# The MLP's rounded high rows written by ScalarE from PSUM, in a two-part transformer kernel

**Profiler page.** The page is one execution under the profiler, slowest core; times in us unless marked ns, Lnnn a source line. Parts: engine busy times, 40 slices in busy tenths (PEclk is TensorE's granted clock), DMA queues, the critical chain, the costliest instruction groups (busy, mean ns, idle before and its releaser), DMA issues.

```text
span 2608.4 us, 65564 instructions
## 1 busy us (share of the span) xinstructions
PE 2523.3 (97%) x23520; PEld 2094.4 (80%) x23520; DVE 2143.9 (82%) x5253; ACT 1405.0 (54%) x2945; POOL 1427.1 (55%) x1406
## 2 busy tenths in 40 slices
PE   6899999999999999999998999999999999999998
PEld 4688888888888888887776788888888888888877
DVE  5798888887787788898999887888898887888875
ACT  3343344334433443344256777777776777777761
POOL 2253444443444355455576666666676766776664
PEclk8899999999999999999999999999999999999999
DMA  3100000010000010000112000000111100110001
GB/s 91 38 18 10 18 2 18 14 36 2 2 2 14 14 42 10 18 26 26 49 38 66 21 17 19 12 16 17 32 32 36 33 29 23 32 32 28 27 29 49
DMA packets 79088, 67.44 MB, mean 26 GB/s; under 512 B 15896, under 2 KB 73368, under 8 KB 78776
## 3 DMA queue, kind: packets, MB, share of 16 engines
q1 hardware_dynamic: 78776, 63.25, 8.1%
HBM read 49.18 MB, written 12.58 MB: 24 GB/s over the span
## 4 chain that ended last, share of the span: by engine, by line
PE 87%; DVE 6%; issue 3%; ACT 2%; POOL 1%; DMA 0%; SPq 0%; DVEq 0%; ACTq 0%; POOLq 0%
PE PS L276 76%; PE PS L974 4%; PE PS L936 1%; PE PS L1004 1%; PE PS L927 1%; PE PS L488 1%; PE PS L498 1%; PE PS L431 1%; PE PS L885 1%; DVE U L3159 1%; DVE PS L3567 1%; PE PS L1034 1%; DVE Z L2997 0%; ACT PR L2227 0%; DVE X L3005 0%
## 5 line engine op out<-in xcount | busy, mean ns | idle before, releaser
L2227 ACT ACTIVATE PR<-PS,SM 128x256 f32<-128x256 f32 (+1 forms) x512 | 280.7, 561 | 136.5 <-DVE SM L3572 135.9
L1913 ACT ACTIVATE FB<-PS,BC 128x512 f32<-128x512 f32 x192 | 133.5, 695 | 322.1 <-PE PS L276 174.9
L3159 DVE TENSOR_TENSOR U<-PS,CST 128x512 f32<-128x512 f32 x384 | 238.0, 681 | 37.5 <-PE PS L276 37.4
L4597 POOL TENSOR_TENSOR RL<-FB,RH 128x512 fp32r<-128x512 f32 x96 | 125.7, 1310 | 219.6 <-DVE RH L3136 219.6
L4819 POOL TENSOR_TENSOR SM<-SM,COL 128x8 f32<-128x8 f32 x128 | 224.6, 1755 | 10.7
L276 PE MATMUL PS<-W2H,RH 128*128 128x256 f32 x768 | 226.1, 294 | 2.2 <-POOL RL L4597 2.2
L3567 DVE CUSTOM_DVE_ANT_0 PS<-PS,MSK 128x256 f32<-128x256 f32 (+1 forms) x512 | 202.5, 436 | 30.5 <-PE PS L276 29.5
L276 PE MATMUL PS<-W2H,RL 128*128 128x256 f32 x768 | 215.8, 281 | 0.0
L276 PE MATMUL PS<-W2L,RH 128*128 128x256 f32 x768 | 215.7, 281 | 0.0
L4609 POOL TENSOR_TENSOR SBD<-SBD,TMP 128x256 f32<-128x256 f32 x84 | 64.8, 772 | 197.0 <-DVE TMP L3151 197.0
L276 PEld LDWEIGHTS PS<-W2H,RH 128*128 128x128 f32 x768 | 145.0, 189 | 25.0 <-issue 20.4
(11 more groups left out here) (268 smaller groups left out, 8467.4 us busy)
## 6 DMA issues: line engine op xcount, KB each, us to landing
PX<-in_L_attn_x SPq DMA_DIRECT2D x16, 512.0 KB, 3.9
TB<-in_k_rot SPq DMA_DIRECT2D x64, 128.0 KB, 2.1
SG<-in_L_attn_W SPq DMA_DIRECT2D x24, 256.0 KB, 2.8
xp_scratch<-PX SPq DMA_DIRECT2D x8, 512.0 KB, 2.9
xs_scratch<-X SPq DMA_DIRECT2D x64, 64.0 KB, 1.5
ZS<-xs_scratch SPq DMA_DIRECT2D x16, 256.0 KB, 2.8
GG<-xp_scratch SPq DMA_DIRECT2D x7, 512.0 KB, 3.7
out<-GG SPq DMA_DIRECT2D x7, 512.0 KB, 2.9
```

The costliest lines, as they stand in the source:

```text
L1913: e.activation(FB[:, hb % 2, :], PS[:, 5, :], ACT.Relu, bias=BC[:, l % 2, 4 + hb:5 + hb]).then_inc(*a_re.up(n, hb))
L2227: t = e.activation(PR[:, par, 256 * i + lo:256 * i + hi], PS[:, 3 + par, 256 * i + lo:256 * i + hi], ACT.Exp, bias=S[:, 40 + 2 * g + i:41 ...
L3159: e.tensor_tensor(heads(U[:, u % 6, :], 4), heads(PS[:, g, :], 4), bcast(CM, 4), ALU.mult).then_inc(*d_mk.up(n, u))
L4597: e.tensor_tensor(RL[:, r, :], FB[:, 0, :], RH[:, r, :].bitcast(F), ALU.subtract).then_inc(*p_rl.up(n, hb))
```

**Starting point.**

| | before |
|---|---|
| median of 3 runs | 2609.28 us (2607.87 to 2610.86) |
| the profiled execution: its time, its span | 2610.22 us, 2608.4 us |
| granted TensorE clock, mean | 0.989 |
| busy: PE, DVE, ACT, POOL | 97%, 82%, 54%, 55% of the span |

**Task.**

```python
def forward(x, Wq, ..., W1, bf1, W2, bf2):
    out = x
    for l in range(L):                    # 3 layers
        ...                               # favor features, causal linear attention
        h = layer_norm(out + a, ln1_g[l], ln1_b[l])
        y = jax.nn.relu(h @ W1[l] + bf1[l]) @ W2[l] + bf2[l]
        out = layer_norm(h + y, ln2_g[l], ln2_b[l])
    return out
```

**Change tried.**

`relu` now issues two activations on the same PSUM bank: the first writes the rounded high rows `RH`, the second the plain rows `FB`, and the semaphore goes up after the second. ScalarE therefore also waits until the `down` that last read this `RH` buffer is done. VectorE's `rounded` is gone; for odd hb `low_row` is left of it, and the calls for even hb are dropped from VectorE's list. `down` and GpSimd's `low_hidden` wait on ScalarE's semaphore.

```diff
         def down(n, hb):
-            e.wait_ge(*d_rh.at(n, hb))
+            e.wait_ge(*a_re.at(n, hb))
...
         def relu(n, hb):
...
+            if hb >= 3 or n > 0:
+                e.wait_ge(*e_dn.at(*((n, hb - 3) if hb >= 3 else (n - 1, hb + 5))))
             l = n // 8
+            e.activation(RH[:, (8 * n + hb) % 3, :], PS[:, 5, :], ACT.Relu, bias=BC[:, l % 2, 4 + hb:5 + hb])
             e.activation(FB[:, hb % 2, :], PS[:, 5, :], ACT.Relu, bias=BC[:, l % 2, 4 + hb:5 + hb]).then_inc(*a_re.up(n, hb))
...
-        def rounded(n, hb):
+        def low_row(n, hb):
             r = (8 * n + hb) % 3
             e.wait_ge(*a_re.at(n, hb))
-            if hb >= 3 or n > 0:
-                e.wait_ge(*e_dn.at(*((n, hb - 3) if hb >= 3 else (n - 1, hb + 5))))
-            e.tensor_copy(RH[:, r, :], FB[:, hb % 2, :]).then_inc(*d_rh.up(n, hb))
-            if hb % 2:
-                e.wait_ge(*d_rh.at(n, hb))
-                e.tensor_tensor(RL[:, r, :], FB[:, hb % 2, :], RH[:, r, :].bitcast(F), ALU.subtract).then_inc(*d_rl.up(n, hb))
+            e.tensor_tensor(RL[:, r, :], FB[:, 1, :], RH[:, r, :].bitcast(F), ALU.subtract).then_inc(*d_rl.up(n, hb))
...
             splits(n, "v")
             add_bv(n, 1)
             if z >= 0: norm2_b(z)
-            rounded(m, 2)
             running(n, 0)
...
             normaliser(n)
-            rounded(m, 3)
+            low_row(m, 3)
...
         def low_hidden(n, hb):
             r = (8 * n + hb) % 3
-            e.wait_ge(*d_rh.at(n, hb))
+            e.wait_ge(*a_re.at(n, hb))
             e.tensor_tensor(RL[:, r, :], FB[:, 0, :], RH[:, r, :].bitcast(F), ALU.subtract).then_inc(*p_rl.up(n, hb))
```

More of the change, by code:

```diff
@@ L163, in build @@
     d_mk, d_ds = ev("d_mk", by(S24, range(16))), ev("d_ds", with_state)
-    d_rh, d_rl = ev("d_rh", by(S24, R8)), ev("d_rl", by(S24, (1, 3, 5, 7)))
+    d_rl = ev("d_rl", by(S24, (1, 3, 5, 7)))
     p_om = ev("p_om", by(range(3)))
@@ L3286, in _ @@
         scale_num(1, 1)
-        rounded(0, 0)
-        rounded(0, 1)
+        low_row(0, 1)
         prologue(3)
@@ L3299, in _ @@
         carry(2)
-        rounded(0, 2)
         add_wo(1)
         norm1_s(1)
-        rounded(0, 3)
-        rounded(0, 4)
+        low_row(0, 3)
         normaliser(2)
@@ L3308, in _ @@
         state(2, 0)
-        rounded(0, 5)
+        low_row(0, 5)
         masks(2, 1)
@@ L3315, in _ @@
         norm1_b(1)
-        rounded(0, 6)
         state(2, 2)
@@ L3327, in _ @@
         scale_num(2, 1)
-        rounded(0, 7)
-        rounded(1, 0)
+        low_row(0, 7)
         splits(2, "m2")
-        rounded(1, 1)
+        low_row(1, 1)
         add_down(0)
@@ L3346, in _ @@
         norm1_s(2)
-        rounded(1, 2)
         masks(3, 0)
         normaliser(3)
-        rounded(1, 3)
-        rounded(1, 4)
+        low_row(1, 3)
         state(3, 0)
@@ L3356, in _ @@
         norm1_b(2)
-        rounded(1, 5)
+        low_row(1, 5)
         state(3, 1)
@@ L3360, in _ @@
         prologue(5)
-        rounded(1, 6)
         state(3, 2)
@@ L3366, in _ @@
         lower(2, 1, 1, 1, a_h, d_h)
-        rounded(1, 7)
+        low_row(1, 7)
         lower(4, 0, 2, 0, a_x, d_x)
@@ L3371, in _ @@
         scale_num(3, 0)
-        rounded(2, 0)
         scale_num(3, 1)
@@ L3380, in _ @@
         splits(4, "a")
-        rounded(2, 1)
-        rounded(2, 2)
+        low_row(2, 1)
         splits(4, "v")
@@ L3392, in _ @@
         norm1_c(3)
-        rounded(2, 3)
-        rounded(2, 4)
+        low_row(2, 3)
         masks(4, 0)
@@ L3399, in _ @@
         splits(4, "m0")
-        rounded(2, 5)
+        low_row(2, 5)
         masks(4, 1)
-        rounded(2, 6)
         norm1_b(3)
@@ L3405, in _ @@
         masks(4, 2)
-        rounded(2, 7)
+        low_row(2, 7)
         state(4, 2)
@@ L3419, in _ @@
         norm2_s(2)
-        rounded(3, 0)
-        rounded(3, 1)
+        low_row(3, 1)
         modulate_a(6)
@@ L3426, in _ @@
         splits(5, "v")
-        rounded(3, 2)
         add_bv(5, 0)
@@ L3437, in _ @@
         normaliser(5)
-        rounded(3, 3)
-        rounded(3, 4)
+        low_row(3, 3)
         state(5, 0)
@@ L3443, in _ @@
         splits(5, "m0")
-        rounded(3, 5)
+        low_row(3, 5)
         norm1_c(4)
@@ L3448, in _ @@
         norm1_b(4)
-        rounded(3, 6)
         state(5, 2)
@@ L3452, in _ @@
         splits(5, "m1")
-        rounded(3, 7)
+        low_row(3, 7)
         lower(4, 0, 0, 1, a_h, d_h)
@@ L3464, in _ @@
         norm2_s(3)
-        rounded(4, 0)
         norm2_c(3)
-        rounded(4, 1)
+        low_row(4, 1)
         splits(6, "a")
@@ L3483, in _ @@
             normaliser(n)
-            rounded(m, 3)
+            low_row(m, 3)
             norm1_c(w)
             state(n, 0)
-            rounded(m, 4)
             masks(n, 1)
             splits(n, "m0")
-            rounded(m, 5)
+            low_row(m, 5)
             state(n, 1)
-            rounded(m, 6)
             masks(n, 2)
             norm1_b(w)
-            rounded(m, 7)
+            low_row(m, 7)
             state(n, 2)
@@ L3506, in _ @@
             if n < 23: scale_num(n, 1)
-            if n < 23: rounded(w, 0)
             if n < 23 and m >= 0: add_down(m)
@@ L3515, in _ @@
             if n < 6: modulate_b(n + 2)
-            if n < 23: rounded(w, 1)
+            if n < 23: low_row(w, 1)
             if n < 23: splits(n + 1, "a")
@@ L3717, in _ @@
         carry(22)
-        rounded(20, 2)
         add_wo(21)
@@ L3722, in _ @@
         masks(22, 0)
-        rounded(20, 3)
-        rounded(20, 4)
+        low_row(20, 3)
         norm1_c(21)
@@ L3730, in _ @@
         state(22, 1)
-        rounded(20, 5)
-        rounded(20, 6)
+        low_row(20, 5)
         masks(22, 2)
@@ L3743, in _ @@
         scale_num(22, 0)
-        rounded(20, 7)
+        low_row(20, 7)
         scale_num(22, 1)
         norm3_c(19)
-        rounded(21, 0)
-        rounded(21, 1)
+        low_row(21, 1)
         splits(22, "m2")
@@ L3759, in _ @@
         running(23, 0)
-        rounded(21, 2)
         running(23, 1)
@@ L3764, in _ @@
         norm1_s(22)
-        rounded(21, 3)
+        low_row(21, 3)
         masks(23, 0)
         normaliser(23)
-        rounded(21, 4)
-        rounded(21, 5)
+        low_row(21, 5)
         state(23, 0)
@@ L3777, in _ @@
         norm1_b(22)
-        rounded(21, 6)
         state(23, 2)
@@ L3785, in _ @@
         state(23, 3)
-        rounded(21, 7)
+        low_row(21, 7)
         splits(23, "m2")
         norm3_b(20)
-        rounded(22, 0)
         scale_num(23, 0)
@@ L3793, in _ @@
         split(P2 + 1)
-        rounded(22, 1)
+        low_row(22, 1)
         add_down(21)
@@ L3797, in _ @@
         norm2_a(21)
-        rounded(22, 2)
         reduce(0, 1)
@@ L3802, in _ @@
         split(P2 + 2)
-        rounded(22, 3)
-        rounded(22, 4)
+        low_row(22, 3)
         add_wo(23)
@@ L3808, in _ @@
         norm1_b(23)
-        rounded(22, 5)
-        rounded(22, 6)
+        low_row(22, 5)
         reduce(0, 0)
@@ L3817, in _ @@
         rotated(0, 0)
-        rounded(22, 7)
+        low_row(22, 7)
         norm3_a(21)
-        rounded(23, 0)
         largest(0, 1)
         largest(0, 0)
-        rounded(23, 1)
+        low_row(23, 1)
         add_down(22)
@@ L3830, in _ @@
         cosine(1, 1)
-        rounded(23, 2)
         rotated(1, 1)
         rotated(1, 0)
-        rounded(23, 3)
+        low_row(23, 3)
         largest(0, 2)
@@ L3840, in _ @@
         norm2_b(22)
-        rounded(23, 4)
         norm3_a(22)
-        rounded(23, 5)
-        rounded(23, 6)
+        low_row(23, 5)
         split(P2 + 3)
@@ L3847, in _ @@
         reduce(2, 1)
-        rounded(23, 7)
+        low_row(23, 7)
         mixed(0)
```

**Outcome.** New time over old: 1.0085, so slower.

| | before | after |
|---|---|---|
| median | 2608.66 us (4 runs) | 2630.16 us (4 runs, 2629.4 to 2634.91) |
| ratio of after to before | | 1.0085, 95% interval 1.0067 to 1.0102 |
| the profiled execution's span | 2608.4 us | 2633.1 us |
| busy: PE, DVE, ACT, POOL | 97, 82, 54, 55% | 96, 79, 57, 54% |

The kernel became 21.5 us slower. The prediction was 2604 us, with a range to 2613. Over the whole span VectorE lost 64 us of busy time, from 2143.9 to 2079.6, and ScalarE gained 108, from 1405.0 to 1513.5. TensorE, with the same 23520 matmuls in the same order, was kept waiting.

What follows compares the result with a forecast made beforehand. TensorE was taken to bound the first half and VectorE to decide at the crossover; 4 us of cast relief plus up to 2 us elsewhere, less about 1 us for ScalarE's longer step, gave 2604 us, range 2596 to 2613.

Steps and rivals of the forecast that it cites:

- TensorE bounds the first half: 700 to 1000 us: TensorE busy 299.12 of 300 us, so any gain there is bounded by 0.9 us of idle.
- ScalarE has room: 700 to 1000 us: ScalarE busy 118.60 of 300 us, much of its idle time a wait for low rows.
- The sizes: Whole change: 192 casts of 425 ns, 80 us, leave VectorE; 192 activations of about 695 ns, 133 us, join ScalarE.
- The strongest way to a slower end: Next block's up product waits 0.7 us longer for the bank, 24 chunks: 17 us less 4, 2622 us; slower had 0.13.
- VectorE's relief in the crossover: From about 1200 us, first into second half: 19 casts of 0.42 us, 8 us off VectorE, half counted, 4 us gain.
- up to 2 us elsewhere: Outside the crossover: small waits were to give up to 2 us of gain.
- The wait for the low rows should shrink: Ahead of ScalarE's step: its waits, 85.8 us for VectorE's and 60.1 for GpSimd's low rows, shrink without the cast queued ahead.

**Why the prediction was wrong.**

The main cause of the slower kernel is the one PSUM bank of the `up` product. It cannot be refilled before ScalarE has read it, and ScalarE now reads it twice, so it is given back 0.6 us later each time. With the same two steps on ScalarE, but the bank freed after the first read, the kernel took 2612.08 us against 2606.53 before; the change took 2630.16 against 2608.66. So 5.5 us of loss stay in place of 21.5 by the medians, and a third of it by the ratios (1.0028, 1.0018 to 1.0039, against 1.0085). About 15 to 16 us, two thirds to three quarters of the loss, hang on when the bank is freed.

- *TensorE bounds the first half, and there "neither the removed nor the added work can move the end by much".* This step failed. TensorE's idle time, 0.9 us of 300, bounds what can be won; it says nothing of what can be lost. An engine without idle time has partners that are just in time or far ahead, and the row does not tell which. At the fifth `up` product of a chunk (hidden block 4) ScalarE was just in time: its activation came straight behind six exponentials, and the matmul started 0.14 us after it. There 0.6 us more on ScalarE became 0.6 us on TensorE in 17 of 20 chunks, 10.3 us in all from 110 to 1180 us. At the second `up` product 11 of 21 chunks had 0.40 to 0.43 us of slack, and 3.7 us were lost in all.
- *ScalarE has room: 118.60 us busy of 300.* True as an average, and of no use: in those six exponentials and what follows it is busy without a gap.
- *The sizes: 192 activations of 695 ns, 133 us more on ScalarE, and 192 casts of 425 ns, 80 us off VectorE.* ScalarE gained 108 us of busy time and VectorE lost 64. In the trace after, two activations in a row start 0.57 to 0.59 us apart, though each row shows 0.69 to 0.74. The loss per chunk at the fifth product is 0.57 to 0.6 us in 16 of the 17 chunks.
- *The strongest way to a slower end: the bank is read 0.7 us longer, one such wait in each of 24 chunks, 17 us, less 4 us of gain, 2622 us.* This was the mechanism, but a slower end had a chance of only 0.13, with no reason given and no place named. Its size was low mainly by the crossover (1180 to 1500 us, where the second half's first steps are mixed in), where the waits for the same rows grew from 2.0 us to 7.2. With the change in chunks 0 to 19 alone the kernel is 11 to 12 us slower (2617.37 us against 2606.53, ratio 1.0047) and the crossover loses 0.6 us in place of 10.2; with the change everywhere, but the bank freed after the first read, it loses 3.3 us. With the wait for the high rows' buffer put back ahead of that release, one matmul there loses 1.1 us. Which part of the other 5 us of the 10.2 belongs to which later wait was not taken apart.
- *VectorE's relief in the crossover, 19 casts, 8 us, half counted, 4 us; up to 2 us elsewhere.* With the casts left out and ScalarE untouched the kernel took 2603.13 us against 2606.53 (ratio 0.9991, 0.9982 to 1.0001). So 4 to 6 us were counted, and the 3.4 us measured are not clear of noise. The place was not right either: in the trace 3.3 us are won from 110 to 1180 us and 0.1 us in the crossover. Of the 3.3 us, 1.9 are two waits for VectorE, in the chunks with which the MLP begins its second and third layer, and 1.3 come just behind the first of them, where the kernel before ran at half the granted clock for 3.4 us.
- *The wait for the low rows should shrink.* It did, GpSimd's from 60.1 us to 7.0, and nothing of it shows on TensorE, since it was ScalarE's idle time.
- Was it ScalarE's longer list rather than the bank? Only for a small share: 4.3 us of new waits behind the fifth `up` product when the bank is freed after the first read. Was it VectorE's list? No: with every cast kept and only the second read added the kernel took 2637.04 us (ratio 1.0119, 1.0101 to 1.0137), slower than the change itself.

The Trainium skill, in Perfetto Trace Analysis, section Matmuls, advises that independent groups of matmuls take turns in different PSUM banks, so that emptying one overlaps with filling the next. All `up` products share bank 5, so a longer emptying goes into TensorE's time wherever too little other work lies between; this case's trace agrees, with 10.8 us in 19 places. The Trainium skill, in Perfetto Trace Analysis, section Optimization Strategy, says that "consistent bubbles", the same gap over and over on the engine that should be full, can mean too few buffers in SBUF or PSUM. The trace after has such a gap, 0.54 us at the same matmul of 17 chunks. A second bank was not tried here.

**What to carry to other kernels.**

Before a second reader is added to a PSUM bank, find every matmul that refills the bank and read how long after the release it starts: where that is the least seen, here 0.14 us, the whole new reader goes into TensorE's time, here 0.6 us. Where it is longer, only what exceeds the slack does: with 0.55 us, 0.16 us were lost. Raise the bank's semaphore at the first read and make the rest from the copy in SBUF. A saturated engine's small idle time caps the gain of a change, never its loss, and work moved off an engine that ends few waits, here 64 us of VectorE's busy time, is worth what those waits were, here about 3 us and not clear of noise.

**What the runs showed of the hardware.**

ScalarE's activations overlap in the records: back to back, 128 x 512 ones start 0.57 us apart while each shows 0.69 to 0.74 us, so a sum of row durations, 695 ns each, overstates a packed stretch by a fifth. The 192 added activations raised ScalarE's busy time by 108 us, 0.57 us each. TensorE's granted clock fell to half for 3.4 us in the kernel before, from 552.1 to 555.5 us, right after the engine had waited 2.0 us for VectorE. Where that wait was 0.5 us, as with the casts left out, it stayed full there.

The cast on ScalarE from SBUF in place of PSUM showed 0.62 us:

```profile
347.44 0.74 ACT L1913 ACTIVATE FB<-PS,BC 128x512 f32<-128x512 f32 x1
...
348.26 0.62 ACT L1917 CAST RH<-FB 128x512 fp32r<-128x512 f32 x1
```

These lines are of the kernel with the bank freed after the first read. Here the second step starts 0.08 us after the first one's end, since it waits for its result.
